# Attention of a four-layer tower: P streams past stationary V, z and its row sums come out transposed, and VectorE divides once per four query tiles

## The edit

V becomes the stationary operand and gets a block of 64 columns of ones between its two heads, so that one 128-column block holds a head's V and the ones; P moves, up to 512 queries at a time. A head's z lands on 64 partitions of the bank, as channels x queries, and its sums, repeated 64 times, on the other 64. ScalarE copies both out; VectorE inverts and multiplies once per quad, for both heads; ScalarE adds the V bias in place. The transposes go. On the side, GpSimd sorts the weights of Q and K directly into their float16 halves, and the factor 1/8 moves into ScalarE's evacuation of Q.

```diff
-            V_hi = sb("V_hi", [128, 2, TILES, 2, 65], f16, st)
-            V_lo = sb("V_lo", [128, 2, TILES, 2, 64], f16, st)
+            V_hi = sb("V_hi", [128, 2, TILES, 3, 64], f16, st)
+            V_lo = sb("V_lo", [128, 2, TILES, 3, 64], f16, st)
-            inv_sum = sb("inv_sum", [128, 2, 4], stack=st)
+            sums = sb("sums", [128, 512], stack=st)
...
-            [("zt", -1, 3), ("qk", 1, 2), ("max", 0, 31)],
+            [("qk", 1, 2), ("max", 0, 31)],
...
+        BIASES = {3: (-1, 3), 7: (0, 0), 15: (0, 1), 19: (0, 2)}
...
# ScalarE
-            def divide(hp, n, first):
+            def copy_z(hp, n, first):
...
-                for t in range(4):
-                    last = nc.scalar.activation(z[:, quad % 2, t, 64 * h:64 * h + 64], bank(4 + n % 2)[:, 65 * t:65 * t + 64],
-                                                ACT.Identity, scale=inv_sum[:, n % 2, t:t + 1])
-                last.then_inc(z_divided, 1)
+                nc.scalar.activation(sums[mine, :], bank(4 + h)[other, :], ACT.Copy)
+                nc.scalar.activation(zT[mine, quad % 2, :], bank(4 + h)[mine, :], ACT.Copy).then_inc(z_copied, 1)
-            def evac_zT(hp, quad, k):
-                act.wait_ge(z_transposed, 4 * hp + quad + 1)
+            def bias_zT(hp, quad):
+                act.wait_ge(z_divided, 4 * hp + quad + 1)
                 alone(act)
-                nc.scalar.activation(zT[:, quad % 2, :], bank(k), ACT.Identity, bias=b_v[:, bass.ds(hp, 1)]).then_inc(zT_ready, 1)
+                nc.scalar.activation(zT[:, quad % 2, :], zT[:, quad % 2, :], ACT.Identity, bias=b_v[:, bass.ds(hp, 1)]).then_inc(zT_ready, 1)
# VectorE
-            def invert(hp, n):
-                dve.wait_ge(PV_done, NS * hp + ENDS[n] + 1)
-                sums = bank(4 + n % 2)[:, 0:260].rearrange("p (t x) -> p t x", x=65)[:, :, 64]
-                nc.vector.reciprocal(inv_sum[:, n % 2, :], sums).then_inc(inverse_sum_ready, 1)
+            def divide(hp, quad):
+                dve.wait_ge(z_copied, 8 * hp + 2 * quad + 2)
+                nc.vector.reciprocal(sums[:], sums[:])
+                dve.drain()
+                nc.vector.tensor_tensor(zT[:, quad % 2, :], zT[:, quad % 2, :], sums[:], ALU.mult).then_inc(z_divided, 1)
...
                 for s in range(NS):
                     if s >= 1:
                         evac_beside(hp, par, units[s - 1][2:], last)
-                    for n, e in enumerate(ENDS):
-                        if e + 3 == s:
-                            invert(hp, n)
                     if s >= 1:
                         low(hp, s - 1)
...
+                    for n, e in enumerate(ENDS):
+                        if n % 2 and e + 3 == s:
+                            divide(hp, n // 2)
# TensorE
                 for k, q, w, at in parts:
-                    for t in range(w):
-                        cols = slice((at + t) * 128, (at + t + 1) * 128)
-                        c = 65 * (q + t - 4 * G)
-                        for X, V, wide in ((PT_hi, V_hi, 65), (PT_hi, V_lo, 64), (PT_lo, V_hi, 65)):
-                            last = nc.tensor.matmul(bank(4 + n % 2)[:, c:c + wide], X[:, s % 3, cols], V[:, par, 8 * b + k, h, 0:wide],
+                    rows, into = slice(at * 128, (at + w) * 128), slice((q - 4 * G) * 128, (q - 4 * G + w) * 128)
+                    for X, V in ((PT_hi, V_hi), (PT_lo, V_hi), (PT_hi, V_lo)):
+                        last = nc.tensor.matmul(bank(4 + h)[:, into], V[:, par, 8 * b + k, h:h + 2, :].rearrange("p g d -> p (g d)"), X[:, s % 3, rows],
-            def transpose_z(hp, quad, at):
-                pe.wait_ge(z_divided, 8 * hp + 2 * quad + 2)
-                for t in range(4):
-                    last = nc.tensor.transpose(bank(at)[:, t * 128:(t + 1) * 128], z[:, quad % 2, t, :], const("ident"))
```

More of the change, by code:

```diff
@@ L121, in build @@
             w_in = sb("w_in", [128, 2, KC, 128], stack=st)
-            w_qk = sb("w_qk", [128, 2, KC, 128], stack=st)
             w_v = sb("w_v", [128, KC, 128], stack=st)
@@ L148, in build @@
             PT_lo = sb("PT_lo", [128, 3, T], f16, st)
-            z = sb("z", [128, 2, 4, 128], stack=st)
-            zT = sb("zT", [128, 2, 512], stack=st)
         with ExitStack() as st:
@@ L240, in build @@
         Kz = XN[:].bitcast(f16).rearrange("p t d -> p (t d)").rearrange("p (r h n) -> p r h n", r=2, h=2)
+        zT = xn[:].rearrange("p u d -> p (u d)").rearrange("p (q t) -> p q t", q=2)
         logitT = xn[0:EXPERTS, :, :].rearrange("p u d -> p (u d)")
@@ L277, in build @@
         wqk_permuted = sem("wqk_permuted")
-        wqk_sorted = sem("wqk_sorted")
         wqk_hi_ready = sem("wqk_hi_ready")
@@ L306, in build @@
         PV_done = sem("PV_done")
-        inverse_sum_ready = sem("inverse_sum_ready")
+        z_copied = sem("z_copied")
         z_divided = sem("z_divided")
-        z_transposed = sem("z_transposed")
         zT_ready = sem("zT_ready")
@@ L417, in build @@
         NQK, NV, NM = 8, 4, 36
-        PER = {"qk": NQK, "v": NV, "max": NM, "shift": 2, "zt": 4, "out": 8}
+        PER = {"qk": NQK, "v": NV, "max": NM, "shift": 2, "out": 8}
+        BIASES = {3: (-1, 3), 7: (0, 0), 15: (0, 1), 19: (0, 2)}
         BESIDE = [
@@ L427, in build @@
             [("max", 0, 34), ("max", 0, 35)],
-            [("zt", 0, 0), ("qk", 1, 4), ("shift", 0, 1)],
+            [("qk", 1, 4), ("shift", 0, 1)],
             [("out", 0, 0), ("qk", 1, 5), ("v", 1, 0)],
@@ L435, in build @@
             [("max", 1, 7), ("max", 1, 8)],
-            [("zt", 0, 1), ("max", 1, 9), ("max", 1, 10)],
+            [("max", 1, 9), ("max", 1, 10)],
             [("out", 0, 2), ("max", 1, 11), ("max", 1, 12)],
@@ L439, in build @@
             [("max", 1, 15), ("max", 1, 16), ("max", 1, 17)],
-            [("zt", 0, 2), ("max", 1, 18), ("shift", 1, 0)],
+            [("max", 1, 18), ("shift", 1, 0)],
             [("out", 0, 4), ("max", 1, 19)],
@@ L444, in build @@
             [("v", 1, 3), ("max", 1, 23)]]
-        AFTER = [("zt", 0, 3), ("out", 0, 6), ("out", 0, 7)]
+        AFTER = [("out", 0, 6), ("out", 0, 7)]
         SIDE_BANKS = (3, 6, 7)
@@ L691, in _ @@
             nc.gpsimd.memset(Qz[:], 0.0)
-            nc.gpsimd.memset(V_hi[:, :, :, :, 64:65], 1.0)
+            nc.gpsimd.memset(V_hi[:, :, :, 1, :], 1.0)
+            nc.gpsimd.memset(V_lo[:, :, :, 1, :], 0.0)
             nc.gpsimd.memset(Kz[:], 0.0).then_inc(rest_zeroed, 1)
@@ L706, in permute @@
                 alone(pool)
[L707 to L713, removed]
+                parts = [(w_in[:, j, :, :].rearrange("p c (h f q r) -> p (c h) f q r", h=2, f=2, q=2)[:, :, f, :, :],
+                          [w_qk16[:, k, j, :, :].rearrange("p c (h q f r) -> p (c h) q f r", h=2, f=2, q=2)[:, :, :, f, :] for k in range(2)])
+                         for j in range(2) for f in range(2)]
+                for src, (high, low) in parts:
+                    last = nc.gpsimd.tensor_scalar(high, src, 1.0, 0.0, ALU.mult, ALU.add)
+                last.then_inc(wqk_hi_ready, 1)
+                pool.wait_ge(wqk_hi_ready, hp + 1)
                 alone(pool)
-                nc.gpsimd.tensor_scalar(w_qk16[:, 0, :, :, :], w_qk[:], 1.0, 0.0, ALU.mult, ALU.add).then_inc(wqk_hi_ready, 1)
-                pool.wait_ge(wqk_hi_ready, hp + 1)
-                nc.gpsimd.tensor_tensor(w_qk16[:, 1, :, :, :], w_qk[:], w_qk16[:, 0, :, :, :], ALU.subtract).then_inc(wqk_permuted, 1)
+                for src, (high, low) in parts:
+                    last = nc.gpsimd.tensor_tensor(low, src, high, ALU.subtract)
+                last.then_inc(wqk_permuted, 1)
                 pool.wait_ge(wv_in, 32 * hp + 32)
@@ L920, in evac_qk @@
                 alone(act)
-                nc.scalar.activation(qf[:, m % 2, :], bank(b), ACT.Identity,
+                nc.scalar.activation(qf[:, m % 2, :], bank(b), ACT.Identity, scale=1.0 if m % 2 else 1.0 / SCALE,
                                      bias=b_in[:, m % 2, bass.ds(hp, 1)]).then_inc(qk_biased, 1)
@@ L925, in evac_v @@
                 act.wait_ge(v_projected, NV * hp + m + 2)
-                nc.scalar.activation(V_hi[:, par, 4 * m:4 * m + 4, :, 0:64], bank(b).rearrange("p (t h d) -> p t h d", t=4, h=2), ACT.Copy).then_inc(v_hi_ready, 1)
+                nc.scalar.activation(V_hi[:, par, 4 * m:4 * m + 4, 0:3:2, :], bank(b).rearrange("p (t h d) -> p t h d", t=4, h=2), ACT.Copy).then_inc(v_hi_ready, 1)
             def exps(hp, s, first):
@@ L942, in high @@
                 nc.scalar.activation(PT_hi[:, s % 3, 0:w], P[:, s % 3, 0:w], ACT.Copy).then_inc(PT_hi_ready, 1)
-            def divide(hp, n, first):
+            def copy_z(hp, n, first):
                 quad, h = n // 2, n % 2
-                act.wait_ge(inverse_sum_ready, 8 * hp + n + 1)
-                if h == 0 and (not first or quad >= 2):
-                    act.wait_ge(z_transposed, 4 * hp + quad - 1)
+                mine, other = slice(64 * h, 64 * h + 64), slice(64 - 64 * h, 128 - 64 * h)
```

(70 more changed lines are left out.)

## The program it belongs to

```python
q, k, v = einsum(x, W_Q) + b_Q, einsum(x, W_K) + b_K, einsum(x, W_V) + b_V
q, k    = rotary(q), rotary(k)
scores  = where(causal, einsum('bqhd,bkhd->bhqk', q, k) / 8, -inf)
pattern = softmax(scores)
z       = einsum('bhqk,bkhd->bqhd', pattern, v)
out     = einsum('bqhd,hdm->bqm', z, W_O) + b_O
```

## Where the time went without the edit

| what | before |
|---|---|
| median of 3 runs (lowest, highest) | 1469.53 us (1464.3, 1472.17) |
| the profiled execution: its own time, span | 1467.45 us, 1465.6 us |
| mean granted TensorE clock of that execution | 0.883 |
| busy: TensorE, VectorE, ScalarE, GpSimd | 1137.6, 1018.4, 694.4, 560.8 us |
| products P times V: three groups of 1152 matmuls | 132.7, 132.4, 131.8 us busy |
| transposes of z: 128 float32 matmuls | 20.8 us busy, 19.1 us idle before them |
| ScalarE's scaling of z: 256 of 128x64 | 59.6 us busy |
| VectorE's inversion: 64 of 128x4 | 11.0 us busy |
| chain of work that ended last, by engine | issue 28%, TensorE 25%, VectorE 23% |

### Its profile

How to read it: one execution, slowest core, us unless ns; L and a number is a source line. 1 busy time by engine, 2 the same in 40 slices (tenths; PEclk the granted TensorE clock), 3 DMA queues, 4 the chain that set the end, 5 groups by cost and what they waited for, 6 DMA issues and landing times.

```text
span 1465.6 us, 34845 instructions
## 1 busy us (share of the span) xinstructions
PE 1137.6 (78%) x11474; PEld 807.0 (55%) x11475; DVE 1018.4 (69%) x2172; ACT 694.4 (47%) x1514; POOL 560.8 (38%) x597
## 2 busy tenths in 40 slices
PE   6775888888797888888897409999927999967766
PEld 5742565665555656565575207777715666643333
DVE  6788878778788878878876341111136888857997
ACT  2331656565666656666687603333313333343332
POOL 7242837648275673827500060000062333303331
PEclk9976999899998989999999759999968999975675
DMA  4514120312203022220300780111030000000000
GB/s 139 198 43 97 36 62 7 72 32 48 57 12 80 13 48 57 48 55 5 88 2 12 220 293 30 32 32 34 24 105 1 0 0 0 1 0 8 14 18 18
DMA packets 72010, 75.05 MB, mean 51 GB/s; under 512 B 34916, under 2 KB 53479, under 8 KB 71751
## 3 DMA queue, kind: packets, MB, share of 16 engines
q1 hardware_dynamic: 69240, 66.16, 16.5%
q0 software_dynamic: 2640, 7.21, 1.4%
HBM read 37.89 MB, written 10.22 MB: 33 GB/s over the span
## 4 chain that ended last, share of the span: by engine, by line
issue 28%; PE 25%; DVE 23%; POOL 6%; DVEq 5%; ACT 5%; SPq 5%; DMA 3%; POOLq 0%; ACTq 0%
DVE row_max L1256 6%; DVE PT_lo L1271 4%; PE banks L1666 4%; PE banks L1747 3%; PE banks L1950 2%; PE banks L1728 2%; PE banks L1701 2%; PE banks L1729 2%; PE banks L1763 2%; POOL sorted_x L767 2%; DVE Lr L1575 2%; DVE AT_lo L1482 2%; ACT AT_hi L1076 1%; DVE m L1571 1%; DMA XN<-lo_k 1%
## 5 line engine op out<-in xcount | busy, mean ns | idle before, releaser
L1271 DVE TENSOR_TENSOR PT_lo<-P,PT_hi 128x1024 f16<-128x1024 f32 (+1 forms) x192 | 221.5, 1155 | 8.3 <-ACT PT_hi L942 4.7
L1256 DVE TENSOR_REDUCE row_max<-banks 128x4 f32<-128x512 f32 x288 | 187.5, 681 | 52.1 <-PE banks L1701 37.3
L934 ACT ACTIVATE P<-banks 128x512 f32<-128x512 f32 (+1 forms) x320 | 165.0, 561 | 77.3 <-PE banks L1731 40.1
L1701 PE MATMUL banks<-K,Q 128*128 128x256 f16 (+3 forms) x480 | 124.2, 316 | 73.8 <-DMA XN<-lo_k 40.9
L942 ACT ACTIVATE PT_hi<-P 128x1024 f16<-128x1024 f32 (+1 forms) x192 | 161.8, 843 | 1.5 <-PE banks L1747 0.9
L1728 PE MATMUL banks<-Q,K 128*128 128x512 f16 (+3 forms) x384 | 133.7, 348 | 3.2 <-DMA Qz<-shift 3.2
L1747 PE MATMUL banks<-V_hi,PT_hi 128*128 128x65 f16 x1152 | 132.7, 200 | 1.3 <-DVE PT_lo L1271 1.2
L1747 PE MATMUL banks<-V_lo,PT_hi 128*128 128x64 f16 x1152 | 132.4, 198 | 0.0
L1747 PE MATMUL banks<-V_hi,PT_lo 128*128 128x65 f16 x1152 | 131.8, 198 | 0.0
L1729 PE MATMUL banks<-Qz,XN 128*128 128x512 f16 (+3 forms) x384 | 130.8, 348 | 0.0
L1666 PE MATMUL banks<-xnT,w_qk 128*128 128x512 f16 x384 | 102.4, 410 | 25.1 <-DVE row_max L1256 11.7
(11 more groups left out here) (276 smaller groups left out, 3010.7 us busy)
## 6 DMA issues: line engine op xcount, KB each, us to landing
W<-in_L_ffn_W SPq DMA_DIRECT2D x16, 1024.0 KB, 12.0
x_in<-in_x SPq DMA_DIRECT2D x16, 512.0 KB, 4.1
K<-hi SPq DMA_DIRECT2D x64, 128.0 KB, 2.4
Q<-hi SPq DMA_DIRECT2D x32, 128.0 KB, 2.3
Q<-lo_q SPq DMA_DIRECT2D x32, 128.0 KB, 2.4
Qz<-hi SPq DMA_DIRECT2D x32, 128.0 KB, 2.3
XN<-lo_k SPq DMA_DIRECT2D x32, 128.0 KB, 2.4
sorted_x<-zeros POOLq DMA_DIRECT2D x23, 128.0 KB, 4.5
```

Of the source, the lines that this page charges most:

```text
L934: nc.scalar.activation(P[:, s % 3, a:e], bank(at)[:, 0:e - a], ACT.Exp).then_inc(probs_ready, 1)
L1256: nc.vector.tensor_reduce(row_max[:, h, 4 * u:4 * u + 4], bank(at).rearrange("p (c t) -> p c t", c=4), AX.X, ALU.max).then_inc(row_max_rea ...
L1271: nc.vector.tensor_tensor(PT_lo[:, s % 3, 0:w], P[:, s % 3, 0:w], PT_hi[:, s % 3, 0:w], ALU.subtract).then_inc(PT_lo_ready, 1)
L1701: last = nc.tensor.matmul(dst, Q2[:, par, h, b * T + q * 128:b * T + (q + 1) * 128], K2[:, par, h, b * T + ks[0] * 128:b * T + (ks[-1] + 1 ...
```

## Expected

TensorE and VectorE were taken as nearly level in attention, each waiting in turn. VectorE's 134 us more, less 53 us filling half its idle time, left 81 us, TensorE's extra mostly hidden: 1550 us, between 1500 and 1610.

## Measured

The edit cost 9.1% of the run time.

| what | before | after |
|---|---|---|
| median (lowest, highest) | 1469.74 us (1464.3, 1472.17), 4 runs | 1601.7 us (1599.98, 1604.88), 4 runs |
| ratio of after to before, 95% interval | | 1.0906 [1.0871, 1.0941], slower |
| span of the profiled execution | 1465.6 us | 1600.5 us |
| VectorE busy; span less busy | 1018.4; 447.2 us | 1146.7; 453.8 us |
| TensorE busy | 1137.6 us | 1211.8 us |

What follows compares the result with a forecast made beforehand.

Steps and rivals of the forecast that it cites:

- A wide reciprocal costs 6.7 ns per element, 3.6 us for 512: VectorE's reciprocal of the sums: 253 ns for 16 elements, plus 496 at 6.7 ns each, about 3.6 us.
- A quad costs VectorE 4.2 us more, 134 us in all: VectorE's division per quad: 3.6 + 0.94 us, less two inversions of 0.17 us; 134 us over 32 quads.
- TensorE's products grow by 79 us, mostly hidden: P times V on TensorE: 23 ns more for each of 3456 products; about 58 us net of transposes, mostly hidden under VectorE.
- ScalarE changes little: ScalarE's work in the attention stage: claimed to change little, no size given.
- VectorE's idle time fills by half, so 134 - 53 = 81 us remain: Attention: new work fills half of VectorE's about 106 us of idle time, leaving 81 us of the 134.
- The other side: Reciprocal at 0.94 us: VectorE gains 49 us, swallowed by idle time; 19.1 us of waiting goes; about 1455 us; faster: chance 0.05.
- the case of no idle time filled: Attention: none of VectorE's idle time takes up the new work, so all 134 us remain.

## Review

### Why the prediction was right in its direction and short in its size

The kernel became 132 us slower, and the main cause is VectorE's wide reciprocal: 3.35 us for a tile of 128x512, 32 times, in the queue that also holds the row maxima TensorE waits for. Each time it and a multiply divide a quad, four query tiles of both heads, in one block of 4.06 us. With the reciprocal cut to 4 columns and all else of the change left in, the kernel took 1494.1 us, 107.6 us less; with the reciprocal and multiply alone put on a spare tile of the old kernel it took 1592.2 us, 122 us more. In the changed kernel 62.2 us of TensorE's waiting stood before the transposes of the top scores; with the work on the spare tile it was 7.0 us there, so that stop is where the loss showed and not its cause.

- *A wide reciprocal costs 6.7 ns per element, 3.6 us for 512.* Right: 3.35 us, and (3346 - 171) / 508 = 6.25 ns for each further element. The estimate came from instructions of 4 and 16 elements. The Trainium skill, page "VectorE: DVE Perf Modes", section "First, the fixed hardware budget", says that the reciprocal is an iterative divide with a repeat count of 8; with the page's clock of 0.96 GHz an estimate from that is 8.3 ns an element. The trace has 6.25 ns, and the measurement decides.
- *A quad costs VectorE 4.2 us more, 134 us in all.* Somewhat high: 3.35 + 0.71 us less two inversions of 0.17 us is 3.7 us, 119 us, since the reciprocal was put at 3.6 us and the multiply at 0.94. VectorE's busy time rose by 128.3 us.
- *TensorE's products grow by 79 us, mostly hidden.* Right for the old kernel: with these columns alone added to it the time was 1474.9 us, 5 us more, 1.0030 [1.0000, 1.0059] of before. In the changed kernel they were not taken out alone; all that is left there beside the reciprocal costs 24 us.
- *ScalarE changes little.* Right: it was busy 694.4 us before, 718.7 us after.
- *VectorE's idle time fills by half, so 134 - 53 = 81 us remain.* **This is the step that failed**; the half was taken without a row behind it. None was filled: over the span VectorE was idle 447.2 us before and 453.8 us after, and over attention, 137 to 802 us before and 141 to 934 us after, 124.3 and 127.4 us. (The prediction's 106 us of idle time was carried over from 90 us of the trace to 630.) The loss was 132 us, close to the whole of the work. The idle time is not one store. In the old kernel's attention VectorE's main waits came in parts of at most 3.9 us. In the changed kernel a 4 us block let TensorE stand for up to 7.0 us, and VectorE then had to wait for TensorE's work in turn. Laid out in pieces of 0.69 us in every one of a head pair's 24 steps, as much work on the spare tile cost 44 us instead of 122 us and left VectorE 57.7 us of idle time in attention: there about half was filled. Splitting the real division into four pieces over two steps did not help: with V's bias and the output projections moved one step later, 1609.3 us against 1600.2 us for the whole division. So small pieces alone are not enough; that it takes many steps is likely but was not shown.
- *The other side: the wide reciprocal costs no more than a multiply, and the time is 1455 us* (by its own terms, 1469.5 less 19.1, it is 1450). It did not come about. The reciprocal took 3.35 us against the multiply's 0.71; and with it cut to 4 columns the rest of the change, transposes gone, was still at 1494.1 us, above the old kernel.

The measured 1601.7 us still lies in the stated range of 1500 to 1610 us because that range reached to the case of no idle time filled, 134 us more. That 134 and the measured 132 agree so well is partly luck: the 134 was VectorE's work alone, priced too high, while 24 of the 132 us came from the rest of the change.

Two things stay open. The rest of the change costs 24 us (1494.1 less 1469.8); VectorE's multiply, 23.9 us in that run, is a likely part, but no run took it out. And the clock's share was not measured apart: after a block TensorE ran at its lower level, 1.2 GHz, for some microseconds (granted clock 0.50 after a stand of 6.47 us). Over attention the change lowered the mean granted clock only from 0.93 to 0.92. An estimate from these is 0.08 x 793 less 0.07 x 665, some 17 us of full-clock time, so the waits themselves are the greater part.

The Trainium skill, page "TensorE: Matmul & The Clock Gate", section "What's actually happening", says that the throttled state is the default and that activity releases it. The trace agrees: the granted clock was 0.50 in the stretch from 479 to 482 us, where TensorE took up work after the stand, and 1.00 from 485 us on.

### What to carry to other kernels

A reciprocal is priced by its elements per partition, so sums replicated over a wide tile are dear: 512 columns cost 3.35 us where 4 cost 0.17 us. Idle time of an engine in a tight loop is not one store: here it took up nothing of 4 us blocks, while as much work in pieces of 0.69 us in every step cost a third of its length. So price a long block at its full length until a run says otherwise, and look for who stands behind it in the same queue. Before a long operation is cut up and moved, look at which other queue stops for its last piece: with the division in four pieces the kernel took 1689.6 us, and 1609.3 us once V's bias and the output projections came a step later.

### What the runs showed of the hardware

- More columns on TensorE were nearly free here: 128 moving columns instead of 65 in 3456 products cost 5 us, while the granted clock from 200 to 830 us rose from 0.94 to 0.98. How much of the longer products the clock paid for was not measured apart. That stretch before, then with the wider products:

```profile
200.00:830.00 630.00, 525.07 (x6142) 372.28 (x6139) 500.46 (x877) 409.78 (x854) 303.28 (x242) 0.94 0.21 53
```

```profile
200.00:830.00 630.00, 571.54 (x6103) 436.65 (x6100) 505.43 (x872) 401.50 (x846) 295.89 (x241) 0.98 0.19 49
```

- The reverse with the reciprocal and multiply on a spare tile of the old kernel: over the same stretch TensorE was busy 478.2 us instead of 525.1 and its mean granted clock was 0.87 instead of 0.94. So such a block can be paid twice, in the stand and in slower work after it; the two shares were not measured apart.
- The reciprocal grew nearly in a straight line with its elements per partition: 0.17 us for 4, 0.69 for 85, 0.94 for 128 and 3.35 for 512, so 6.2 to 6.4 ns for each element beyond the fourth.
